# Third unit's projections from the tensor engine, closing stage reordered with floors as activation bias, weights stored in two transfers

## The diff under test

Unit 2's q and k come from PE with their pair-swapped copies, as those of units 0 and 1; only units 3 to 7 go through the copy and the swap by DMA. To make room, unit 1's gate and value projections use the other PSUM bank, and the centred gate and value weights are made after the first scores. In the closing stage the floor of each token becomes the bias operand of ACT's square root, one activation for each tile of 128 tokens instead of one for each part; the transpose, the copy and the five matmuls that brought the floor into PSUM go. The order of variances, roots, turns and projections changes, the last gate scaling moves from DVE to POOL, and two bias additions move into ACT's closing stage. After the second normalisation the shift goes, and mean and root are applied in one operation. The expert weights are made and stored in two transfers, of tiles 0 to 11 and of tiles 12 to 15. In the routing several small DVE operations go or move behind the lanes, and the one-hot lanes of the last six tiles are made on ACT by a square and a Relu.

```diff
+ACT_LANES = 6
+DVE_LANES = [(0, 4), (4, 8), (8, TILES - ACT_LANES)]
...
+third_q_parts = attn[:, 0:2 * UNIT].rearrange("p (s n) -> p s n", s=2)
...
 
 hidden_banks = [bank_y, score_banks[:, 0, :]]
 turn_banks = [bank_x, bank_y]
...
     def swap_pairs(m):
         b = m % SWAPS
-        sp.wait_ge(qk_copied, m - 1)
+        sp.wait_ge(qk_copied, m - 2)
...
-    sp.dma_start(out_bias[:, :], out_b).then_inc(out_bias_in, 16)
-    swap_pairs(2)
     load_x(2)
...
-    sp.wait_ge(weight_done, 2)
-    with nc.allow_non_contiguous_dma(reason="a few weights per token"):
...
+    def store_weights(c):
+        tiles = slice((0, EARLY_ROUTED)[c], (EARLY_ROUTED, TILES)[c])
+        sp.wait_ge(weight_done, c + 1)
...
+    for g in range(3):
+        store_rows(g)
+    store_weights(0)
+    store_rows(3)
+    store_rows(4)
+    store_weights(1)
...
-        pool.tensor_tensor(q_sum[m % 2][:, :], q_parts[:, 0, :], q_parts[:, 1, :], ALU.add).then_inc(q_summed, 1)
+        parts = third_q_parts if m == 2 else q_parts
+        pool.tensor_tensor(q_sum[m % 2][:, :], parts[:, 0, :], parts[:, 1, :], ALU.add).then_inc(q_summed, 1)
...
     def normalise2(g):
         pool.wait_ge(rstd2_done, g + 1)
         for t in range(*PARTS[g]):
-            last = pool.tensor_scalar(rows[:, t, 0:D], rows[:, t, D:2 * D], rstd2[:, t:t + 1], shift2[:, t:t + 1],
-                                      ALU.mult, ALU.add)
+            last = pool.tensor_scalar(rows[:, t, 0:D], rows[:, t, D:2 * D], mean_var2[:, t, 0:1], rstd2[:, t:t + 1],
+                                      ALU.subtract, ALU.mult)
         last.then_inc(xn2_done, 1)
 
     add_k(0)
     add_q(0)
     add_k(1)
     add_q(1)
+    add_q(2)
+    add_k(2)
     roots(0)
-    for m in range(UNITS - 2):
+    add_gate_bias(0)
+    for m in range(1, UNITS - 2):
         add_q(m + 2)
         multiply_k(m + 2)
         add_k(m + 2)
@@ -399,21 +409,18 @@
             roots({1: 1, 3: 2, 4: 3}[m])
         add_gate_bias(m)
     add_gate_bias(UNITS - 2)
-    square(0)
     add_gate_bias(UNITS - 1)
-    square(1)
-    square(2)
-    for g in range(4):
+    for g in range(3):
+        square(g)
+    for g in range(len(PARTS)):
         scale_gate(g)
-        if g == 0:
-            add_out_bias(3)
     for g in range(len(PARTS)):
         normalise2(g)
 
     last_row = pool.to_reg(TOKENS - 1)
     pool.wait_ge(indices_done, 1)
     pool.wait_ge(rows_out, 16 * len(PARTS))
-    pool.wait_ge(weights_out, 16)
+    pool.wait_ge(weights_out, 32)
     for t in range(TILES):
         pool.indirect_dma_start(out=got_rows[:, t, :], out_offset=None, in_=token_rows[:, :],
                                 in_offset=bass.IndirectOffsetOnAxis(ap=indices[:, t:t + 1], axis=0),
...
     def head_roots(g):
-        first, end = PARTS[g]
-        act.wait_ge(hvar_done, max(g + 1, 2))
-        nc.scalar.activation(head_std[:, first:end, :],
-                             var_banks[g][:, HEADS * first:HEADS * end].rearrange("p (t h) -> p t h", h=HEADS), ACT.Sqrt
-                             ).then_inc(hstd_done, 1)
+        if g == 0:
+            act.wait_ge(floors_done, 1)
+        act.wait_ge(hvar_done, g + 1)
+        for t in range(*PARTS[g]):
+            last = nc.scalar.activation(head_std[:, t, :], var_banks[g][:, HEADS * t:HEADS * t + HEADS], ACT.Sqrt,
+                                        bias=head_eps[:, t:t + 1])
+        last.then_inc(hstd_done, 1)
...
     split_q(0, range(GH // 2))
+    add_out_bias(0)
+    add_out_bias(1)
     act.wait_ge(wgv_done, 1)
     nc.scalar.activation(wgv_centred[:, :, :], bank_y[:, 0:UNIT].rearrange("p (s f) -> p s f", s=2), ACT.Copy
                          ).then_inc(wgv_copied, 1)
-    split_q(1, range(GH // 2))
-    copy_qk(2)
-    split_q(1, range(GH // 2, GH - 1))
+    split_q(1, range(GH - 1))
     copy_values(0, bank_y)
     split_q(1, range(GH - 1, GH))
     copy_qk(3)
-    for c in range(2):
-        add_out_bias(c)
+    split_q(2, range(GH // 2))
+    copy_values(1, bank_x)
+    even_heads(0)
     copy_gate(0, bank_y).then_inc(gv_copied, 1)
-    add_out_bias(2)
-    for m in range(1, UNITS - 1):
+    copy_gate(1, bank_x).then_inc(gv_copied, 1)
+    split_q(2, range(GH // 2, GH))
+    copy_qk(4)
+    close_gate(0)
+    for m in range(2, UNITS - 1):
...
-    act.wait_ge(floors_turned, 1)
-    nc.scalar.activation(eps_rows[:, :], bank_x[0:TILES, 0:P], ACT.Copy).then_inc(floors_copied, 1)
     close_gate(UNITS - 2)
-    even_heads(UNITS - 2)
     close_gate(UNITS - 1)
     nc.scalar.activation(unused[:, 1:2], warm[:, 0:1], ACT.Sqrt)
+    even_heads(UNITS - 2)
     head_roots(0)
+    square_unit(UNITS - 2)
     head_roots(1)
-    square_unit(UNITS - 2)
+    even_heads(UNITS - 1)
     head_roots(2)
-    even_heads(UNITS - 1)
     square_unit(UNITS - 1)
+    add_out_bias(2)
+    head_roots(3)
+    head_roots(4)
+    add_out_bias(3)
     act.wait_ge(late_consts_in, 32)
     nc.scalar.activation(before_ones[:, 0, :], const("before"), ACT.Copy).then_inc(converted, 1)
-    head_roots(3)
...
-    act.wait_ge(below_done, 2)
-    nc.scalar.activation(powers[:, :, :], below_top[:, :, :], ACT.Exp).then_inc(powers_done, 1)
+    nc.scalar.activation(pair_steps[:, :, EXPERTS], const("pair_base"), ACT.Copy).then_inc(converted, 1)
+    for c in range(2):
+        tiles = slice((0, EARLY_ROUTED)[c], (EARLY_ROUTED, TILES)[c])
+        act.wait_ge(below_done, c + 1)
+        nc.scalar.activation(powers[:, tiles, :], below_top[:, tiles, :], ACT.Exp).then_inc(powers_done, 1)
     nc.scalar.activation(unused[:, 2:3], warm[:, 0:1], ACT.Silu)
 
+    late = TILES - ACT_LANES
+    act.wait_ge(slot_split, 2)
+    nc.scalar.activation(lane_f[:, :], slot_bits[:, 1, late:TILES], ACT.Copy).then_inc(lane_step, 1)
+    act.wait_ge(lane_step, 1)
+    for t in range(ACT_LANES):
+        last = nc.scalar.activation(lane_off[:, t, :], iota_h[:, :], ACT.Square, bias=lane_f[:, t:t + 1], scale=-1.0)
+    last.then_inc(lane_step, 1)
+    act.wait_ge(lane_step, 2)
+    nc.scalar.activation(in_lane[:, late:TILES, :], lane_off[:, :, :], ACT.Relu, bias=1.0, scale=-1.0
+                         ).then_inc(act_lanes_done, 1)
...
-        if m < 2:
+        if m < 3:
...
     rotate_q(1)
+    rotate_q(2)
     dve.wait_ge(causal_in, 16)
     for m in range(UNITS - 1):
         mask_scores(m, 0)
-        if m >= 1:
+        if m == 0:
+            rotate_k(2)
+        else:
             odd_heads(m - 1)
         mask_scores(m, 1)
         if m == 0:
             statistics(0, QT)
-        if m < UNITS - 2:
+        elif m < UNITS - 2:
...
         dve.wait_ge(std2_done, g + 1)
-        inverted = step(nc.vector.reciprocal(rstd2[:, tiles], std2[:, tiles]))
-        dve.wait_ge(dve_step, inverted)
-        nc.vector.scalar_tensor_tensor(out=shift2[:, tiles], in0=mean_var2[:, tiles, 0], scalar=-1.0,
-                                       in1=rstd2[:, tiles], op0=ALU.mult, op1=ALU.mult).then_inc(rstd2_done, 1)
+        nc.vector.reciprocal(rstd2[:, tiles], std2[:, tiles]).then_inc(rstd2_done, 1)
...
                                 best_rank[:, tiles].unsqueeze(2).broadcast_to(shape), ALU.is_equal
                                 ).then_inc(chosen_done, 1)
 
+    def weigh(first, end):
+        c = first // EARLY_ROUTED
+        tiles = slice(first, end)
+        dve.wait_ge(powers_done, c + 1)
+        dve.wait_ge(chosen_done, c + 1)
+        dve.wait_ge(weights_reset, 3)
+        chain(nc.vector.tensor_reduce(power_sum[:, tiles], powers[:, tiles, :], AX.X, ALU.add))
+        chain(nc.vector.reciprocal(top_weight[:, tiles], power_sum[:, tiles]))
+        nc.vector.tensor_tensor(expert_weights[:, tiles, 0:EXPERTS], chosen[:, tiles, :],
+                                top_weight[:, tiles].unsqueeze(2).broadcast_to([P, end - first, EXPERTS]), ALU.mult
+                                ).then_inc(weight_done, 1)
+
...
     odd_heads(UNITS - 2)
     mask_scores(UNITS - 1, 1)
     invert_heads(0)
     invert_heads(1)
+    odd_heads(UNITS - 1)
     invert_heads(2)
-    odd_heads(UNITS - 1)
     close_attention(0)
     invert_heads(3)
     close_attention(1)
     invert_heads(4)
-    scale_last_gate()
     close_attention(2)
     statistics2(0)
     close_attention(3)
@@ -808,85 +840,61 @@
     choose(0, EARLY_ROUTED)
     invert_std2(3)
     invert_std2(4)
+    weigh(0, EARLY_ROUTED)
     choose(EARLY_ROUTED, TILES)
-    dve.wait_ge(chosen_done, 2)
...
+    weigh(EARLY_ROUTED, TILES)
+
     dve.wait_ge(ranks_done, 1)
     ranks = hidden_banks[0][:, 0:P].rearrange("p (t e) -> p t e", e=EXPERTS)
...
-    before = step(nc.vector.tensor_tensor(counts_before[:, :, :], counts_to[:, :, :],
...
-    ends = step(nc.vector.tensor_scalar(edges[:, 1, :], counts_to[:, :, TILES - 1], float(P - 1), None, ALU.add))
...
-    placed = step(nc.vector.tensor_tensor(place[:, :, :], ranks,
...
-    own_place = step(nc.vector.tensor_tensor(place_chosen[:, :, :], place[:, :, :], chosen[:, :, :], ALU.mult))
...
```

(152 more changed lines are left out.)

124 lines of the change are left out of this document (40 added, 84 removed).

## The program it belongs to

```python
xn = layernorm(x)
q, k = xpos(xn @ W_Q, down=False), xpos(ctx @ W_K, down=True)   # rotation of pairs
v = ctx @ W_V
ret = ((q @ k.T) * decay_mask) @ v                               # causal, per head
ret = (ret - mean(ret)) / sqrt(var(ret) + 1e-5)                  # per head, 8 wide
x = x + ret * silu(xn @ g_w.T + g_b) @ out_w.T + out_b
xn = layernorm(x)
scores = softmax(xn @ Wg + bg); e = argmax(scores)               # 8 experts
x = x + scores[e] * (silu(xn @ W1[e] + b1[e]) @ W2[e] + b2[e])   # hidden width 512
```

## Baseline

| | |
|---|---|
| time, median of 3 runs | 144.32 us (141.51 to 144.42) |
| the profiled execution's own time | 141.35 us |
| its span | 139.5 us |
| mean granted TensorE clock | 0.926 of full speed |
| busy: PE, DVE, POOL, ACT | 114.2, 86.8, 80.2, 70.5 us |
| first gather of rows starts | 83.71 us |
| expert products in the chain (both layers) | 29% of the span |

### One profiled run, no edit

The page is one execution under the profiler, slowest core; times in us unless marked ns, Lnnn a source line. Parts: engine busy times, 40 slices in busy tenths (PEclk is TensorE's granted clock), DMA queues, the critical chain, the costliest instruction groups (busy, mean ns, idle before and its releaser), DMA issues.

```text
span 139.5 us, 4391 instructions
## 1 busy us (share of the span) xinstructions
PE 114.2 (82%) x1439; PEld 93.7 (67%) x1439; DVE 86.8 (62%) x260; ACT 70.5 (51%) x208; POOL 80.2 (57%) x101
## 2 busy tenths in 40 slices
PE   6989856999998689999801686699999999999820
PEld 2778443875785488999500232599999999999710
DVE  0097459888987564349989993346666566555310
ACT  2236857488897763223645000345666555666600
POOL 3062357977999967510793008777774665455550
PEclk9999998699999997799996558999999999999995
DMA  4993438411168992000089701433432111111110
GB/s 123 285 326 103 150 117 233 138 42 71 51 230 305 386 413 115 0 5 0 0 301 271 53 0 39 117 106 96 117 89 74 38 40 42 40 38 42 40 38 0
DMA packets 13317, 16.30 MB, mean 117 GB/s; under 512 B 3952, under 2 KB 9840, under 8 KB 13296
## 3 DMA queue, kind: packets, MB, share of 16 engines
q1 hardware_dynamic: 11440, 12.38, 28.3%
q0 software_dynamic: 1280, 3.22, 8.0%
q10 hardware_dynamic: 576, 0.43, 1.0%
HBM read 11.23 MB, written 3.22 MB: 104 GB/s over the span
## 4 chain that ended last, share of the span: by engine, by line
PE 47%; POOL 17%; issue 13%; DVE 11%; DMA 7%; ACT 1%; ACTq 0%; POOLq 0%; DVEq 0%
PE product_banks L1225 15%; PE score_banks L1217 7%; PE bank_y L1217 7%; DMA token_rows<-expert_weights 5%; POOL k_parts L327 5%; POOL rstd L359 3%; PE bank_y L954 3%; DVE stats L748 2%; POOL k_sum L338 2%; POOL gate L350 2%; DMA got_rows<-token_rows,indices 2%; PE score_banks L1079 2%; POOL got_rows L418 2%; POOL q_sum L344 2%; PE product_banks L1029 2%
## 5 line engine op out<-in xcount | busy, mean ns | idle before, releaser
L1225 PE MATMUL product_banks<-w_all,squares 128*128 x184 | 24.8, 278 | 0.7 <-ACT squares L610 0.7
L610 ACT ACTIVATE squares<-bank_y,b_all 128x128 f32<-128x128 f32 x48 | 13.7, 368 | 22.2 <-PE bank_y L1217 22.2
L418 POOL DMA_INDIRECT got_rows<-token_rows,indices x16 | 16.8, 1052 | 13.9 <-DMA token_rows<-expert_weights 9.3
L423 POOL DMA_INDIRECT out<-got_rows,indices x16 | 16.5, 1032 | 13.5 <-DVE got_rows L925 13.5
L1225 PEld LDWEIGHTS product_banks<-w_all,squares 128*128 128x128 f32 x184 | 22.3, 191 | 1.0 <-issue 0.9
L680 DVE TENSOR_TENSOR sim<-score_banks,cst 128x1024 f32<-128x1024 f32 x16 | 19.4, 1217 | 3.0 <-PE score_banks L1010 3.0
L446 ACT ACTIVATE q_heads<-q_sum,cst 128x256 f32<-128x256 f32 x30 | 13.7, 503 | 8.0 <-POOL q_sum L344 8.0
L925 DVE SCALAR_TENSOR_TENSOR got_rows<-product_banks,got_rows 128x128 f32 x23 | 8.1, 351 | 15.4 <-PE product_banks L1225 15.4
L610 ACT ACTIVATE squares<-score_banks,b_all 128x128 f32<-128x128 f32 x44 | 12.6, 369 | 8.0 <-PE score_banks L1217 8.0
L1029 PE MATMUL product_banks<-sim,strips 64*32 64x128 f32 x512 | 11.5, 292 | 3.0 <-DVE retT L688 2.1
L954 PE MATMUL bank_y<-warm 128*128 128x512 bf16 x24 | 10.2, 591 | 4.1 <-DVE slot_parts L851 2.9
(11 more groups left out here) (175 smaller groups left out, 216.2 us busy)
## 6 DMA issues: line engine op xcount, KB each, us to landing
w_all<-in_w SPq DMA_DIRECT2D x8, 512.0 KB, 7.2
rows<-rows SPq DMA_DIRECT2D x12, 128.0 KB, 2.8
token_rows<-rows SPq DMA_DIRECT2D x3, 512.0 KB, 4.0
x_all<-in_x SPq DMA_DIRECT2D x4, 256.0 KB, 5.2
xT<-in_x_t SPq DMA_DIRECT2D x3, 256.0 KB, 5.1
ctxT<-in_ctx SPq DMA_DIRECT2D x3, 256.0 KB, 5.3
b_all<-in_b SPq DMA_DIRECT2D x1, 512.0 KB, 11.2
token_rows<-rows SPq DMA_DIRECT2D x2, 256.0 KB, 4.5
```

The source lines that it names most:

```text
L418: pool.indirect_dma_start(out=got_rows[:, t, :], out_offset=None, in_=token_rows[:, :], in_offset=bass.IndirectOffsetOnAxis(ap=indices[:, ...
L423: pool.indirect_dma_start(out=out[:, :], out_offset=bass.IndirectOffsetOnAxis(ap=indices[:, t:t + 1], axis=0), in_=got_rows[:, t, D:2 * D] ...
L610: last = nc.scalar.activation(hiddenT[r][:, c, :], h_bank[:, P * c:P * c + P], ACT.Silu, bias=b1_all[:, bass.ds((v & (EXPERTS - 1)) * HC + ...
L1225: last = mm(y_banks[r][:, 0:D], hiddenT[r][:, c, :], w2_all[:, bass.ds(experts[i] * (HC * D) + c * D, D)], start=(c == 0), stop=(c == HC - 1))
```

## A guess before measuring

Three serial stretches before an unchanged expert stage were taken to bound the kernel; 2, 2 and 1.8 us sum to 5.8 us, from 141.35 to 135.6 us, raised to 136.8 us for reordering and slower runs, range 133.5 to 140.5 us.

## Measured

Change in run time: +3.7%.

The changed kernel takes 146.99 us (median of 4 runs, 145.57 to 147.70) against 142.95 us for the kernel before (141.51 to 144.42). The ratio is 1.037, with a 95% interval of 1.023 to 1.052: slower. The profiled execution took 146.51 us, with a span of 144.7 us and a mean granted clock of 0.88. Executions of this program lie several microseconds apart, so the medians here are over all executions, while the ratios go by the undisturbed ones of each kernel, which for the kernel before are the lower ones.

What follows compares the result with a forecast made beforehand.

Steps and rivals of the forecast that it cites:

- Attention start, 2 us: Start of attention: unit 2 needs no swap, so unit 3 rotates near 20.5 us instead of 22.6 us; 2 us.
- Closing, 2 us: Closing stage: five floor matmuls, 1.7 us together, leave the chain and last products move ahead of variances; 2 us.
- Routing, 1.8 us: Routing before the first gather: weights land near 80.5 us, then the indices bind at about 81 us; 1.8 us.
- three quarters of the weights sent some 2 us earlier and the rest a short transfer: Routing: the split transfer was to land the weights near 80.5 us, with the first gather at 82.8 us before.
- the way to the other side: Late weights queue, ACT's roots delay turns, POOL's pace swallows the early start: time near 142 us; within 2% had 0.13.
- Whatever the first gather gains, the end gains: Expert stage: its 23 pairs are left alone by the change, so a gain at the first gather reaches the end.

## Review

### Why the prediction was wrong

The prediction was 136.8 us, with about 2 us saved in each of three stretches (the start of attention, the closing stage, the routing), and gave a kernel slower by over 2% a chance of 4%. The kernel came out slower: 146.99 us against 142.95 us over all executions, and by the undisturbed ones a ratio of 1.037 (1.023 to 1.052). Below, "closing" runs from the scores of the last attention unit to DVE's product with the third turned gate, and "tail" from there to the first gather of rows.

**The main cause was not in the sum.** The diff drops the shift that DVE computed and lets POOL apply mean and root in one instruction, with subtract and multiply in place of multiply and add. The sum has no term for this change, and so takes the instruction at its old cost; that is the step that failed. It takes 804 ns per tile (median) instead of 444 ns, and sixteen of them 13.9 us instead of 7.1 us. That made POOL the owner of the path to the gather: the last rows left at 81.6 us, the last weights landed at 86.2 us, and the first gather started at 87.15 us instead of 83.71 us. With this instruction alone put back, and the shift that it reads, the kernel took 142.5 us, ratio 1.005 (0.999 to 1.012). With only the pair of operations changed in the kernel before, the instruction took 787 ns at the least and the first gather came at 89.04 us; with only its scalar operands changed it took 443 ns (median).

**It is not the whole distance.** From 136.8 to 146.99 us are 10.2 us. The instruction put back is worth 4.5 us of them. With idle matmuls in TensorE's gaps on top of that, the kernel took 135.97 us, another 6.6 us less. So the instruction is what made the kernel slower than the one before, and the other 5.7 us lie in TensorE's clock, as far as the idle matmuls show.

**Attention start, 2 us: right, in part by luck.** Unit 3's rotation was put near 20.5 us and came at 20.61 us; the scores of the last unit came 2.3 us earlier. The way there was to be a copy near 15.9 us and then a swap by DMA of about 4.8 us. The copy came at 14.90 us and its swap, issued at 15.53 us, had landed before the rotation began: DVE was masking scores until then, and no idle time stands ahead of the rotation.

**Closing, 2 us: near in work, wrong in clock.** Removing five floor matmuls and reordering was counted at the rate of the rows of before. But in the changed kernel TensorE's granted clock fell to 0.50, 1.2 GHz, for about 13.6 us; in the kernel before it was about 3.4 us. It fell at 48.6 us, in a wait of 0.83 us ahead of the products of the last unit. The closing took 18.9 us instead of 15.9 us. Like for like the closing did shrink, by 0.8 to 1.9 us of the 2 us counted: an execution of the old order that also had about 13.7 us at half clock closed in 20.8 us, three of the new order in 18.9, 20.0 and 20.0 us. With the old instruction and idle matmuls in the gaps the clock stayed at 1.00 and the closing took 12.8 us. The Trainium skill, in "TensorE: Matmul & The Clock Gate", Part 1, says that the clock gate goes by how busy TensorE has been and lists two states, 1.2 and 2.4 GHz; the trace agrees on the two levels, with whole windows at 0.50 and at 1.00, and the run with idle matmuls bears out the rest.

**Routing, 1.8 us: wrong.** The indices were put near 81 us, 0.8 us earlier, and came at 81.06 us. That is luck: the 81 us left out the 4 us that attention and closing were to save ahead of it, and these two together saved nothing. Counted from the product with the third turned gate the indices came 1.3 us earlier (17.3 instead of 18.6 us), and with the old instruction put back not at all (18.7 us). Nor did they bind. The second step that failed is "three quarters of the weights sent some 2 us earlier and the rest a short transfer". With the slow instruction the last transfer could not be issued until 81.97 us, since it was put behind the last rows. Nor was the rest short: its 18 KB took 6.15 to 6.92 us in four profiles and 4.27 us in one, against 6.33 to 7.41 us for the 72 KB in one transfer. With the old instruction put back it was issued 13.2 us after the product with the third turned gate (64.51 to 77.68 us) instead of 12.4 us, as DVE weighs the tokens twice. The tail with the old instruction was 20.5 to 21.0 us in the runs, against 20.6 us before: the routing edits together gained nothing; the split alone was not run. The prediction named this queue as the way to the other side, but only as a reason for no change.

**The expert stage was not constant.** "Whatever the first gather gains, the end gains" held in direction, but the end lost more than the gather: 57.5 us from gather to end instead of 55.8 us. TensorE stood idle for 4.46 us ahead of the stage instead of 1.07 us, and the first pairs ran at half clock. The slow operations alone do this: with only them changed in the kernel before, the idle time was 6.40 us and the stage took 57.7 us. But they are not the only way to it. With the old instruction put back in the changed kernel the idle time was 0.85 us, and still the second and third products ran mostly at half clock (2.05 and 1.69 us instead of about 1.1 us) and the stage took 57.3 us.

**What is left without the two losses.** With the old instruction and TensorE kept busy the kernel took 135.97 us, ratio 0.968 (0.958 to 0.979). Its profile is 5.6 us shorter than that of the kernel before: 2.4 us in attention, 3.1 us in the closing, 0.1 us in the tail and none in the expert stage. This is near the 136.8 us, but it does not show that the rest of the change is worth so much: the idle matmuls are not in the change, and they may shorten the kernel before as well, which was not run.

Not settled: why the new order shows the long half-clock stretch in all three of its profiles without idle matmuls in the gaps (about 13.6 us), while the old order shows it in one of three (about 3.4, 3.4 and 13.7 us), and which gap decides.

### What to carry to other kernels

Folding two instructions into one is a saving only if the one keeps its price: an instruction whose operations change needs a row of its own in the sum, as here on GpSimd, and it is best measured alone. When a reorder shortens the work ahead of a TensorE stage, look at the gaps it leaves and at the granted clock after them; here the closing took 12.8 us at full clock and 18.9 to 20.0 us with about 13.6 us of it at half. Do not price a part of a transfer by its share of the bytes: what the wait sees is the landing of the last part, and a quarter of the bytes took 6.15 to 6.92 us in four of five profiles, against 6.33 to 7.41 us for the whole.

### What the runs showed of the hardware

- On GpSimd, the same `tensor_scalar` over 128x128 float32 takes 443 to 452 ns (medians of five runs) with multiply, add and 804 to 810 ns (three runs, 787 ns at the least) with subtract, multiply, whichever of two pairs of scalar operands it reads. By the least times in the kernel before and in the changed one, 442 and 787 ns, the excess is 345 ns over 128 elements of a partition, an estimate of 2.7 ns an element. The trace does not show why; other pairs of operations were not tried.
- The time of an execution goes with TensorE's granted clock. Of thirteen executions of the kernel before on one chip, five took 145.84 to 147.92 us at a mean granted clock of 0.877 to 0.885, and eight 140.24 to 142.71 us at 0.905 to 0.927. Profiles of the old order show one place where such time goes: two with about 3.4 us of half clock in the closing have a closing of 15.8 to 15.9 us, one with about 13.7 us has 20.8 us. With the new order, the old instruction and nineteen idle matmuls in TensorE's gaps, four executions lay within 0.5 us (135.68 to 136.15 us, at 0.942 to 0.950).
- The landing of a small transfer hangs on more than its size. 72 KB of 36-byte pieces took 6.33, 7.36 and 7.41 us in three profiles. The last quarter, 18 KB in pieces of the same size, took 6.38, 6.80 and 6.92 us when issued 2.2 us after the first three quarters, with two transfers of rows between; issued 4.3 us after them it took 4.27 us in one execution and 6.15 us in another of the same kernel. What decides between these was not found.
